# Third attention of a four-layer block: other PSUM banks for one set of score blocks, and one copy of queries moved

### What does this kernel compute?

```python
def _L2_xattn_ref(x, context, ln_gamma, ln_beta, w_q, w_kv, w_out, b_out, gate):
    xn = _layernorm(x, ln_gamma, ln_beta)
    q = (xn @ w_q).reshape(B, SQ, NUM_HEADS, DIM_HEAD)
    kv = context @ w_kv
    k, v = jnp.split(kv, 2, axis=-1)
...
    scores = jnp.einsum('bqhd,bkhd->bhqk', q * SCALE, k)
    attn = jax.nn.softmax(scores, axis=-1)
    out = jnp.einsum('bhqk,bkhd->bqhd', attn, v).reshape(B, SQ, INNER)
    out = out @ w_out + b_out
    return out * jnp.tanh(gate[0])
...
x = x + _L2_xattn_ref(_layernorm(x, axis=-1), ctx_1024, ...)
```

### What was edited?

The two blocks of the first pair's second half are written to banks 4 and 6 instead of 2 and 3, and no longer wait for the first exponentials; they wait instead until the queries of steps 1 and 2 have been copied out of these banks. The next blocks, which are in banks 2 and 3 again, wait for exponentials 1 and 2. The first pair's values, in bank 4, wait for four exponentials instead of two. ScalarE copies the third step of queries (pairs 4 and 5) ahead of the first shift rows instead of between the first pair's exponentials. The fourth step stays where it is.

```diff
--- before.py
+++ after.py
@@ -1357,23 +1357,31 @@
                                 start=True, stop=True, skip_group_check=True)
         ins.then_inc(s["m_tr"].sem, 1)
 
+    def score_banks(self, i):
+
+        return self.sides if i == 1 else self.scored
+
     def scores(self, pe, p, hf):
 
         c, s = self.core, self.s
         i = 2 * p + hf
+        banks = self.score_banks(i)
+        if i == 1:
+            pe.wait_ge(*s["q_full"].at(4))
         if hf == 0:
             pe.wait_ge(*s["m_cp"].at(p + 1))
             if p % 2 == 0:
                 pe.wait_ge(*s["q_full"].at(p // 2 + 2))
         for k in range(2):
             r = slice(DW * k, DW * k + DW)
-            wait(pe, s["exped"], 2 * i + k - 1)
-            pe.matmul(self.scored[k][:, :], self.minus[r, :], over(self.rows[r, p % 2, :], 2), start=True, stop=False, skip_group_check=True)
+            if i >= 2:
+                pe.wait_ge(*s["exped"].at(k + 1 if i == 2 else 2 * i + k - 1))
+            pe.matmul(banks[k][:, :], self.minus[r, :], over(self.rows[r, p % 2, :], 2), start=True, stop=False, skip_group_check=True)
         for kk in range(2):
             kc = 2 * hf + kk
             for k in range(2):
                 r = slice(DW * k, DW * k + DW)
-                ins = pe.matmul(self.scored[k][:, kk * S:kk * S + S], c.ks2[r, p, kc * P:kc * P + P], self.qs2[r, p, :], start=False, stop=True,
+                ins = pe.matmul(banks[k][:, kk * S:kk * S + S], c.ks2[r, p, kc * P:kc * P + P], self.qs2[r, p, :], start=False, stop=True,
                                 skip_group_check=True)
                 if kk == 1:
                     ins.then_inc(s["s2"].sem, 1)
@@ -1381,7 +1389,7 @@
     def values(self, pe, p, half):
         c, s = self.core, self.s
         if half == 0:
-            pe.wait_ge(*s["exped"].at(4 * p + 2))
+            pe.wait_ge(*s["exped"].at(4 * p + (2 if p else 4)))
             wait(pe, s["un"], p - 1)
             if p < 2:
                 pe.wait_ge(*s["q_full"].at((3, 4)[p]))
@@ -1485,18 +1493,17 @@
                 wait(act, s["halved"], 2 * (p - 1))
             for k in range(2):
                 act.wait_ge(*s["s2"].at(4 * p + 2 * hf + k + 1))
-                act.activation(self.pT[p % 2][:, k, 2 * hf:2 * hf + 2, :], self.scored[k][:, :].rearrange("p (k q) -> p k q", k=2),
+                act.activation(self.pT[p % 2][:, k, 2 * hf:2 * hf + 2, :], self.score_banks(2 * p + hf)[k][:, :].rearrange("p (k q) -> p k q", k=2),
                                ACT.Exp).then_inc(s["exped"].sem, 1)
         for b in range(3):
             self.leading_queries(act, b)
-            if b < 2:
-                self.queries(act, b)
+            self.queries(act, b)
         act.wait_ge(*s["zeroed"].at(3))
         shift_rows(0)
         for p in range(HP):
             exponentials(p, 0)
-            if p < 2:
-                self.queries(act, p + 2)
+            if p == 1:
+                self.queries(act, 3)
             exponentials(p, 1)
             if p + 1 < HP:
                 shift_rows(p + 1)
```

### What did one profiled run look like?

How to read it: one execution, slowest core, us unless ns; L and a number is a source line. 1 busy time by engine, 2 the same in 40 slices (tenths; PEclk the granted TensorE clock), 3 DMA queues, 4 the chain that set the end, 5 groups by cost and what they waited for, 6 DMA issues and landing times.

```text
span 330.4 us, 6294 instructions; the slowest of 8 cores (329.1 to 330.6 us)
## 1 busy us (share of the span) xinstructions
PE 312.5 (95%) x2330; PEld 188.7 (57%) x2330; DVE 208.5 (63%) x586; ACT 168.6 (51%) x348; POOL 83.3 (25%) x148
## 2 busy tenths in 40 slices
PE   8899999999999999999998899999899999899986
PEld 2244446547334448989955455656689934344464
DVE  3989944944687735544447598786422159996543
ACT  2467764451588854333464544342444435676352
POOL 5500141290210102000020775750480031000000
PEclk9999999999999999999999999999999999999999
DMA  7689994038980163000077000000700000000000
GB/s 171 135 153 338 354 289 148 1 77 175 245 254 2 35 115 77 0 3 0 0 269 242 2 0 2 0 2 0 231 4 2 1 0 2 0 2 3 0 0 16
DMA packets 10689, 27.67 MB, mean 84 GB/s; under 512 B 1627, under 2 KB 5284, under 8 KB 10276
## 3 DMA queue, kind: packets, MB, share of 16 engines
q1 hardware_dynamic: 10228, 26.44, 28.8%
q10 hardware_dynamic: 432, 0.85, 1.1%
HBM read 25.79 MB, written 1.44 MB: 82 GB/s over the span
## 4 chain that ended last, share of the span: by engine, by line
PE 73%; DVE 9%; issue 8%; ACT 4%; POOL 2%; POOLq 0%; DVEq 0%; ACTq 0%
PE ps L961 12%; PE ps L976 9%; PE ps L509 5%; PE ps L528 5%; PE ps L1376 4%; PE ps L1393 3%; PE ps L495 3%; PE ps L481 3%; PE ps L114 2%; PE ps L1233 2%; DVE junk L722 2%; PE ps L1244 2%; PE ps L456 2%; PE ps L446 2%; PE ps L1371 1%
## 5 line engine op out<-in xcount | busy, mean ns | idle before, releaser
L722 DVE CUSTOM_DVE_ANT_0 junk<-ps,masks 128x512 bf16<-128x512 f32 x64 | 41.2, 687 | 6.3 <-PE ps L481 5.7
L961 PE MATMUL ps<-xn,weights_a 128*128 128x256 f32 x186 | 43.0, 380 | 0.0
L677 ACT ACTIVATE pbuf<-ps 128x512 f32<-128x512 f32 x64 | 35.9, 596 | 7.2 <-PE ps L509 6.8
L961 PEld LDWEIGHTS ps<-xn,weights_a 128*128 128x128 f32 x186 | 34.1, 190 | 4.0
L509 PE MATMUL ps<-qs,ks 98*128 98x256 bf16 (+1 forms) x192 | 30.3, 273 | 0.6 <-ACT qs L660 0.2
L1488 ACT ACTIVATE pbuf<-ps 128x512 f32<-128x512 f32 x32 | 17.4, 595 | 24.6 <-PE ps L1376 24.6
L528 PE MATMUL ps<-pbuf,vs 128*9 128x256 f32 x384 | 27.9, 381 | 0.6 <-ACT pbuf L677 0.3
L1534 DVE TENSOR_REDUCE mx<-ps 128x1 f32<-128x512 f32 x32 | 20.6, 685 | 12.0 <-PE ps L1344 11.9
L995 ACT ACTIVATE pbuf<-ps,cols 128x256 f32<-128x256 f32 x32 | 15.1, 474 | 24.7 <-PE ps L961 22.9
L677 ACT ACTIVATE pbuf<-sc 128x512 f32<-128x512 f32 x32 | 20.0, 630 | 11.0 <-DVE sc L732 11.0
L1035 DVE SCALAR_TENSOR_TENSOR xs<-ps,gate_we,xs 128x128 f32<-128x128 f32 x32 | 9.9, 347 | 24.2 <-PE ps L976 23.9
(11 more groups left out here) (257 smaller groups left out, 575.8 us busy)
## 6 DMA issues: line engine op xcount, KB each, us to landing
weights_a<-in_ffn_w SPq DMA_DIRECT2D x8, 512.0 KB, 11.0
weights_a<-in_ffn_w SPq DMA_DIRECT2D x2, 2048.0 KB, 13.6
ks<-k_slots SPq DMA_DIRECT2D x6, 384.0 KB, 8.0
wide<-in_wide_w SPq DMA_DIRECT2D x1, 2048.0 KB, 20.0
weights_b<-in_ffn_w SPq DMA_DIRECT2D x4, 512.0 KB, 24.3
weights_a<-in_ffn_w1a SPq DMA_DIRECT2D x4, 512.0 KB, 10.0
weights_a<-in_ffn_w1b SPq DMA_DIRECT2D x4, 512.0 KB, 11.1
k_slots<-kparts SPq DMA_DIRECT2D x9, 128.0 KB, 3.4
```

Source lines behind the costliest of these rows:

```text
L677: act.activation(c.pT[g % 2][:, n % GROUP, 2 * hf:2 * hf + 2, :], scores, ACT.Exp).then_inc(s["exped"].sem, 1)
L722: dve.tensor_tensor_reduce(c.junk[:, k, :], c.ps[2 * (u % 2) + k][:, :], other[q], 1.0, -3.4e38, ALU.add, ALU.max, c.mx[:, q, n:n + 1]).th ...
L961: ins = pe.matmul(c.ps[i % 4][:, g * S:g * S + S], w[:, e, f * P:f * P + P], c.xnT[:, :], start=True, stop=True)
```

### How long did it take before?

| what | value |
|---|---|
| median of 3 runs | 332.77 us (332.25 to 333.15) |
| profiled execution, its own time | 333.29 us |
| its span, slowest core (core 4) | 330.6 us |
| PE, DVE, ACT, POOL busy over the span | 95%, 63%, 51%, 25% |
| granted TensorE clock, 168 to 228 us | 1.00 |
| first score blocks of the third attention, last output of it on TensorE | 177.21 us, 229.76 us |
| VectorE's parts for the second pair's shift rows ready | 180.42 us |

### What did the forecast say?

TensorE was taken to bound the rest; second shift rows 1.0 us earlier at best, less 0.1 us for VectorE's branch, sum 0.9 us, with perhaps 0.1 us lost later: 331.9 us against 332.77, range 331.1 to 332.9.

### Did it help?

The kernel needs nearly the same time, 0.33% less.

The kernel after took 332.62 us in the median of 12 runs; the kernel before, run beside it, took 333.32 us. The medians lie 0.70 us apart. One execution of each kernel (355.15 us before, 375.58 us after) was in a second, slower state of the chip; the ratio is taken from the fast executions alone and is 0.9967, 95% interval [0.9951, 0.9983]: about 1.1 us less. In the profiled execution (331.27 us) the slowest core is again core 4, with a span of 329.2 us.

What follows compares the result with a forecast made beforehand.

Steps and rivals of the forecast that it cites:

- Start of the second exponentials: Start of the third attention: second score blocks issue at about 178.5 us, so these exponentials start at about 179.8 instead of 180.80.
- The query copy costs nothing in its new place: ScalarE ahead of the first shift rows: the 0.60 us copy fits into 1.40 us of idle time before 176.77 us.
- VectorE's branch takes 0.1 us back: Second shift rows: 1.0 us earlier at best, but VectorE's parts, ready at 180.42 us, and four small transposes take back 0.1.
- The gain comes through to the end: Rest of the kernel: the earlier start should last to the end, less perhaps 0.1 us on the way.
- the 0.1 us that was allowed for losses: Between the earlier start and the kernel's end: perhaps 0.1 us of the gain would be lost on the way.
- TensorE bounds the rest: From 200 us: TensorE is busy 10.00 of 10.00 us, VectorE 8.03; nothing is added to TensorE, so the gain should last.
- The feared collision behind 188 us: VectorE's maxima and reciprocals collide; a leading block waits 1.75 us more, giving 333.8 us; slower by over 0.3% had chance 0.06.

### Why was the prediction right, and what was mis-sized?

The measured outcome is 0.33% less time, interval 0.17 to 0.49%; the forecast was 0.26% less (331.9 us, about 0.9 us under 332.77), with 0.39 for faster by over 0.3% and 0.55 for within 0.3%. The size lies close to that bound, so neither is told apart by the interval. By itself the interval (0.5 to 1.6 us) could not confirm a forecast of 0.9 us; the traces do.

**Main cause.** Before, the second half of the first pair's scores waited for the exponentials to leave banks 2 and 3. With banks 4 and 6, out of which the queries have been copied and which nothing else needs yet, this wait is gone, and the second pair's shift rows come 0.98 us earlier (4.02 instead of 5.00 us behind the first ones). With the banks changed and a 0.60 us query copy still in ScalarE's gap the attention ended 0.85 us earlier than before; with the copy moved and the old banks it ended 0.00 us earlier (53.01 in both, ratio 1.0011 [0.9994, 1.0028]). Taking the copy out as well gave the last 0.12 us. A wait is needed as long as the banks are shared, since the second blocks overwrite what the exponentials still read. The Trainium skill, PSUM — Partial Sum Buffer, "PSUM bank collisions raise a hardware error", asks for more: PSUM is to be guarded by semaphores by bank (more finely by bank and quadrant), not by address. The trace shows the wait (0.47 us, and two matmuls spread over 0.87 us instead of 0.38) and its removal by another bank; no run here shows a collision.

**Start of the second exponentials.** The forecast let the second score blocks follow the leading matmuls directly and added 1.28 us, the distance from first matmul to first exponential that the first blocks had; that made the exponentials about 1.0 us earlier. Measured on core 0: 178.37 + 1.28 = 179.65, which is the row's own time, and 1.01 us earlier than before. Right.

**The query copy costs nothing in its new place**, ahead of the first shift rows. Right: on core 0 it starts at 175.13, ends at 175.72, and the first shift rows stay at 176.63.

**VectorE's branch takes 0.1 us back.** The second shift rows need not only the exponentials but also the parts that VectorE makes of the row maxima, transposed by TensorE. This was the mis-sized term of the sum. The exponentials came 1.01 us earlier and the shift rows 0.98, so 0.03 us was taken back. The parts are ready at 180.10 + 0.17 = 180.27 on core 0, as before, the transposes run from 180.33 to 180.61, and the shift rows start at 180.65, while the exponentials (179.65 + 1.09) are listed until 180.74: the two branches meet within 0.1 us. The forecast did not name that the next leading matmuls stand ahead of the transposes on TensorE and now wait 0.40 us for the same maxima; this cost nothing here, as the transposes start 0.06 us behind the parts. The branch is real all the same. With the leading block that feeds VectorE issued behind the second scores, the exponentials ended earlier and still the shift rows came 1.32 us later than after, and the kernel lost the whole gain and 0.35 us more in the attention.

**The gain comes through to the end.** Right, and without the 0.1 us that was allowed for losses: 0.98 us at the second shift rows, 0.98 at the sixth exponentials, 0.97 at the last operation of the attention, 1.0 in the span of the core that reached the attention at the same time in both traces. The reason given, that TensorE bounds the rest, holds only in part. TensorE is busy 10.00 of 10.00 us from 200 to 210 us, but the chain of work that ended last goes through VectorE's maxima and reciprocal for 5.43 us: on core 0 from 188.68 to 194.11 us before, and from 187.70 to 193.13 us after; leading matmuls follow. Pieces of that chain (start us, us, what), before and then after:

```profile
188.68 1.30 DVE mx L1534 x2
...
194.15 0.39 PE ps L1344 x2
```

```profile
187.70 1.30 DVE mx L1541 x2
...
193.18 0.39 PE ps L1344 x2
```

VectorE's part kept its length and only started 0.98 us earlier, and that is why nothing was lost there. The other new wait of the change, the first pair's values for four exponentials instead of two, doesn't hold anything up either: on core 0 the values start at 182.48 instead of 183.46 us, long after the fourth exponential (180.74).

**The feared collision behind 188 us** didn't come. The fear was that maxima and reciprocals would meet on VectorE and a leading block would wait for one reciprocal of 1.75 us more, which was put at 333.8 us (331.9 + 1.75 is 333.65). VectorE's reciprocal is as far from the maxima ahead of it as before. Timeline of VectorE on core 0, before:

```profile
188.68 1.29 DVE L1534 TENSOR_REDUCE mx<-ps 128x1 f32<-128x512 f32 x2 [1.40 <-PE ps L1344]
...
190.69 1.75 DVE L1547 RECIPROCAL qfull<-ps 128x256 f32<-128x256 f32 x1
```

The same after:

```profile
187.70 1.29 DVE L1541 TENSOR_REDUCE mx<-ps 128x1 f32<-128x512 f32 x2 [1.40 <-PE ps L1344]
...
189.72 1.74 DVE L1554 RECIPROCAL qfull<-ps 128x256 f32<-128x256 f32 x1
```

From maxima to reciprocal it is 2.01 and 2.02 us.

What stays open is the difference between 0.97 us in the traces and 1.1 us (0.5 to 1.6) in the ratio. The interval covers it; the core executions with a mean granted clock above 0.998 have mean spans of 329.64 us before (186 of them) and 328.55 after (67), 1.09 us apart, with a scatter of 0.36 us between single ones, and those were not run side by side.

### What carries over to other kernels?

At the start of a software pipeline, buffers that later stages will use are still empty: a bank of the values can hold a block of scores once, and the pipeline is primed one step earlier, here at no visible cost. Look for who ends the wait, not for what fills it: the 0.60 us copy stood exactly in the gap, and taking it out alone changed nothing, because the gap was made by a bank. When such a wait goes, read off how far behind the next branch is. Here VectorE's branch was ready within 0.1 us of the exponentials, so a further gain on the score side should have brought next to nothing without an earlier leading block; this is worked out from the rows, no run tried it.

### What did the runs show of the hardware?

VectorE's cast of 4 columns takes 0.17 us in most rows, but 0.42 us with the leading block issued late: on core 0 it starts at 181.37 and is done at 181.79, just after GpSimd's tensor_tensor that runs from 180.50 to 181.76. This agrees with the Trainium skill, SBUF — State Buffer, "Who interferes with whom": some of VectorE's copies and casts share a port pair with GpSimd, and the later one waits until the earlier has finished.

With the leading block issued late, TensorE waited 1.48 us in a stretch where it was busy 0.97 of 3.00 us. On one core of eight a granted clock of 0.58 followed in the next 3 us, in which TensorE was busy all the time; this is mostly the level of 1.2 GHz. That core ended the attention 54.94 - 53.36 = 1.58 us later than the other seven, which had the same wait and kept the full clock. A kernel on eight cores is timed by the slowest, so such a wait can cost more than an undisturbed core shows: 0.35 us in the trace of such a core, about 1.1 us in the ratio (1.0032 [1.0017, 1.0047]). That the clock makes up the difference is supported by 41 of 96 core executions with a mean clock of 0.998 or less, against 38 of 224 before; where it fell in those is not recorded.
